# A turn of a fused attention stage: tail statistics, tail division and first half of the unit choice moved forward, first embedding half moved back

## The diff under test

Two uses of the bank list, `E0` and `UTt`, and the calls that belong to them, change places. On TensorE the first half of the embedding goes from behind the second maxima to behind the transposes `UT0`, `UT1` (and `UTt`, `KQt`, where there are any); the second scores go from between the two second projections to behind `UT0`; the transpose `UTt` of the tail goes from ahead of the tail maxima to behind `UT1`. On VectorE the addition of the first embedding half and the tail division follow the same order; the statistics of the next tail go from the end of the turn to ahead of the first rotation; the unit choice is split in two, and its first half goes there too. On GpSimd the root for the next tail goes forward with the statistics.

```diff
@@ -61,8 +61,8 @@
 CWIDTH = sum(CONSTS.values())
 
 
-STEADY = [("PV1", 4), ("PV2", 4), ("X", 1), ("V0", 1), ("QK0", 1), ("E0", 0), ("V1", 1), ("QK1", 1), ("UT0", 4), ("UT1", 4),
-          ("KQt0", "1"), ("KQt1", "1"), ("E1", 0), ("AT", 4), ("XTt", "0"), ("ATt", "8"), ("UTt", "7"), ("PV0", 3),
+STEADY = [("PV1", 4), ("PV2", 4), ("X", 1), ("V0", 1), ("QK0", 1), ("V1", 1), ("QK1", 1), ("UT0", 4), ("UT1", 4), ("UTt", "7"),
+          ("KQt0", "1"), ("KQt1", "1"), ("E0", 0), ("E1", 0), ("AT", 4), ("XTt", "0"), ("ATt", "8"), ("PV0", 3),
           ("QKt", "0"), ("KQ0", 1), ("KQ1", 1), ("RK", "12"), ("MT", 2), ("Vt", "0"), ("KQ2", 1), ("WO", 4), ("WOt", "8")]
 ROUNDS = [("M0", 2), ("S0", 3), ("M1", 2), ("S1", 3), ("M2", 2), ("T", 2), ("S2", 3)]
 TURNS = 4 * (NG - 1) + 12 + 1
@@ -672,24 +672,27 @@
                 if t.mid is not None:
                     have("KQ2", t.mid)
                     maxs(t.mid, 1)
-                if t.new is not None:
-                    embed(t.new, 0)
                 if t.pre is not None:
                     project("V1", t.pre, xnT, w_qkv, 1, slice(2 * D, 3 * D + NE))
-                if t.at is not None:
-                    scores(t.at, 1)
-                if t.pre is not None:
                     project("QK1", t.pre, xnT, w_qkv, 1, slice(0, 2 * D))
                 if t.fin is not None:
                     for j in range(JG):
                         have(f"PV{j}", t.fin)
                     turn_values("UT0", t.fin, Usb[t.fin % 2], tok(0))
+                if t.at is not None:
+                    scores(t.at, 1)
+                if t.fin is not None:
                     turn_values("UT1", t.fin, Usb[t.fin % 2], tok(1))
+                if t.tail[7] is not None:
+                    pe.wait_ge(usbt_copied, 4 * t.tail[7] + 4)
+                    turn_values("UTt", t.tail[7], UsbT, slice(0, P))
                 if t.tail[1] is not None:
                     g = t.tail[1]
                     pe.wait_ge(rrt_ready, g + 1)
                     turn_heads("KQt0", g, rrt, 1, range(0, 4))
                     turn_heads("KQt1", g, rrt, 1, range(4, 6))
+                if t.new is not None:
+                    embed(t.new, 0)
                 if t.mid is not None:
                     maxs(t.mid, 2)
                 if t.new is not None:
@@ -707,9 +710,6 @@
                 if t.tail[8] is not None and not t.hurried:
                     have("UTt", t.tail[8])
                     turn_tokens("ATt", t.tail[8], attt, 1)
-                if t.tail[7] is not None:
-                    pe.wait_ge(usbt_copied, 4 * t.tail[7] + 4)
-                    turn_values("UTt", t.tail[7], UsbT, slice(0, P))
                 if t.mid is not None:
                     maxs_tail(t.mid)
                 if t.at is not None:
@@ -959,6 +959,9 @@
                 if t.at is not None:
                     causal(t.at, 0)
                 send(t.t, 1)
+                if t.t % 4 == 3 and (t.t + 1) // 4 < NG:
+                    root(LN1T, (t.t + 1) // 4, 1)
+                    spread_tail((t.t + 1) // 4)
                 if t.t == 0:
                     root(LN1T, 0, 1)
                     spread_tail(0)
@@ -991,9 +994,6 @@
                     if n < 2:
                         pool.wait_ge(stage_set, 1)
                     prepare(pool, K, H, n)
-                if t.t % 4 == 3 and (t.t + 1) // 4 < NG:
-                    root(LN1T, (t.t + 1) // 4, 1)
-                    spread_tail((t.t + 1) // 4)
 
 
         @block.vector
@@ -1111,14 +1111,18 @@
                 then(dve.tensor_reduce(mx[:], lg, AX.X, ALU.max))
                 dve.tensor_tensor(z[:], lg, per_choice(mx[:]), ALU.subtract).then_inc(z_ready, 1)
 
-            def choose(u):
-
-                pmax, OH = K.pmax[:, cols(u), :], K.OH
+            def divide_choices(u):
+
+                pmax = K.pmax[:, cols(u), :]
                 dve.wait_ge(e_ready, u + 1)
                 then(dve.tensor_reduce(total[:], ez[:], AX.X, ALU.add))
                 then(dve.reciprocal(mx[:], total[:]))
                 then(dve.tensor_tensor(ez[:], ez[:], per_choice(mx[:]), ALU.mult))
                 then(dve.tensor_reduce(pmax, ez[:], AX.X, ALU.max))
+
+            def mark(u):
+
+                pmax, OH = K.pmax[:, cols(u), :], K.OH
                 then(dve.tensor_tensor(z[:], ez[:], per_choice(pmax), ALU.is_equal))
                 then(dve.tensor_tensor(z[:], z[:], order, ALU.mult))
                 then(dve.tensor_reduce(total[:], z[:], AX.X, ALU.max))
@@ -1219,19 +1223,17 @@
                     g = t.tail[9]
                     dve.wait_ge(g_emptied[bank("WOt", g)], nth("WOt", g))
                     aggr(LN2T, 1, stats(LN2T, 0, ht[g % 4][:]))
+                g = (t.t + 1) // 4
+                if t.t % 4 == 3 and g < NG:
+                    aggr(LN1T, 1, norm_tail(g))
+                if t.tail[11] is not None and not t.hurried:
+                    divide_choices(t.tail[11])
                 if t.pre is not None:
                     if t.pre:
                         dve.wait_ge(rr_ready, 2 * t.pre - 1)
                     rotate("QK0", t.pre, 0, ropeA[:, 0, :], ropeB[:, 0, :])
                 if t.mid is not None:
                     reduce_max(t.mid, 1)
-                if t.new is not None:
-                    b = t.new
-                    if b >= 8:
-
-                        dve.wait_ge(rows_out[b % 2], stored(b - 8))
-                    g = take("E0", b)
-                    emptied("E0", b, dve.tensor_tensor(h[b % 8][:, 0, :], g[:, 0:D], base[:, 0, :], ALU.add))
                 if t.pre is not None:
                     if t.pre:
                         dve.wait_ge(rr_ready, 2 * t.pre)
@@ -1243,6 +1245,18 @@
                         dve.wait_ge(g_filled[bank("AT", b - 1)], nth("AT", b - 1))
                     for k in range(2):
                         divide(f"UT{k}", b, k, att[:, k, :])
+                if t.tail[7] is not None:
+                    if t.tail[7]:
+
+                        dve.wait_ge(g_filled[bank("ATt", t.tail[7] - 1)], nth("ATt", t.tail[7] - 1))
+                    divide("UTt", t.tail[7], 2, attt[:])
+                if t.new is not None:
+                    b = t.new
+                    if b >= 8:
+
+                        dve.wait_ge(rows_out[b % 2], stored(b - 8))
+                    g = take("E0", b)
+                    emptied("E0", b, dve.tensor_tensor(h[b % 8][:, 0, :], g[:, 0:D], base[:, 0, :], ALU.add))
                 if t.mid is not None:
                     reduce_max(t.mid, 2)
                 if t.new is not None:
@@ -1281,15 +1295,12 @@
                     rotate("QKt", g, 2, ropeAt[:], ropeBt[:])
                 if t.hurried and t.tail[12] == NG - 2:
                     position(t.tail[12])
-                if t.tail[7] is not None:
-                    if t.tail[7]:
-
-                        dve.wait_ge(g_filled[bank("ATt", t.tail[7] - 1)], nth("ATt", t.tail[7] - 1))
-                    divide("UTt", t.tail[7], 2, attt[:])
                 if t.tail[10] is not None:
                     soften(t.tail[10])
                 if t.tail[11] is not None:
-                    choose(t.tail[11])
+                    if t.hurried:
+                        divide_choices(t.tail[11])
+                    mark(t.tail[11])
                 if t.new is not None:
                     b = t.new
                     if t.pre is not None:
@@ -1309,7 +1320,6 @@
                     dve.tensor_copy(woT[:], R[0:KC, 1, 0:4 * (KC + 1)].rearrange("p (j c e) -> p j c e", j=2, c=2)).then_inc(wo_copied, 1)
                 g = (t.t + 1) // 4
                 if t.t % 4 == 3 and g < NG:
-                    aggr(LN1T, 1, norm_tail(g))
                     scale_tail(g)
```

## What the kernel has to compute

```python
h = patches @ W_embed + b; h = concat(cls, h) + pos_embed      # 197 tokens
h = concat([h, txt], axis=1)                                   # 274 tokens x 192, 32 images
x = layernorm(h)
q, k = rope(x @ Wq + bq), rope(x @ Wk + bk); v = x @ Wv + bv
weights = softmax(causal(q @ k.T / 4))                         # 12 heads of 16
h = h + (weights @ v) @ Wo + bo
x = layernorm(h)
common choice = argmax softmax(x @ Wsc + bsc);  unique choice = argmax softmax(x @ Wsu + bsu)
dropped = rank of the token by probability within its common expert >= N / 4
out = h + ffn(common expert) + dropped * ffn(unique expert)    # 192 -> 768 -> 192
```

## Where the time went without the edit

| | before |
|---|---|
| median of 3 runs | 1292.92 us |
| profiled execution, its time | 1290.01 us |
| its span | 1287.9 us |
| PE busy | 1170.2 us, 91% |
| DVE busy | 854.1 us, 66% |
| ACT busy | 574.6 us, 45% |
| POOL busy | 638.6 us, 50% |
| mean granted clock of TensorE | 0.949 |

### Profiler output for the unedited kernel

How to read it: one execution, slowest core, us unless ns; L and a number is a source line. 1 busy time by engine, 2 the same in 40 slices (tenths; PEclk the granted TensorE clock), 3 DMA queues, 4 the chain that set the end, 5 groups by cost and what they waited for, 6 DMA issues and landing times. The chain is left out here.

```text
span 1287.9 us, 32465 instructions
## 1 busy us (share of the span) xinstructions
PE 1170.2 (91%) x12302; PEld 999.5 (78%) x12302; DVE 854.1 (66%) x1932; ACT 574.6 (45%) x1055; POOL 638.6 (50%) x1094
## 2 busy tenths in 40 slices
PE   5889999999999999999999998854999999999993
PEld 3667777778777877777787876644999999999993
DVE  5556767777776777777776777645997755554441
ACT  1134444444443444444543544333445555555540
POOL 4133334344653554553563454352633777764575
PEclk8899999999998999999998999776999999999997
DMA  6011121122321422322332221248776888977651
GB/s 204 21 42 37 48 72 48 49 61 83 114 64 60 128 78 60 115 98 59 103 112 59 81 94 55 64 153 331 247 259 228 242 258 271 290 236 255 222 186 32
DMA packets 84509, 168.01 MB, mean 130 GB/s; under 512 B 16590, under 2 KB 57845, under 8 KB 84352
## 3 DMA queue, kind: packets, MB, share of 16 engines
q1 hardware_dynamic: 70688, 139.90, 34.3%
q0 software_dynamic: 13664, 26.00, 5.6%
HBM read 123.85 MB, written 45.45 MB: 131 GB/s over the span
## 5 line engine op out<-in xcount | busy, mean ns | idle before, releaser
L1834 ACT ACTIVATE Gl<-h_ps,W 128x256 f32<-128x256 f32 x264 | 116.3, 474 | 174.0 <-PE h_ps L1744 165.9
L789 ACT ACTIVATE PT<-round_banks 128x1752 f32<-128x1752 f32 x96 | 156.6, 1631 | 77.6 <-PE round_banks L621 77.0
L926 POOL TENSOR_SCALAR_AFFINE_SELECT PT<-PT 128x512 f32<-128x512 f32 x192 | 117.8, 640 | 138.9 <-ACT PT L789 138.3
L1755 PE MATMUL y_ps<-W,Gl 128*128 128x192 f32 x1056 | 182.9, 328 | 0.0
L1755 PEld LDWEIGHTS y_ps<-W,Gl 128*128 128x128 f32 x1056 | 172.9, 191 | 0.0
L1744 PE MATMUL h_ps<-XH,Wh 128*128 128x256 f32 x528 | 149.1, 299 | 6.7 <-DVE Wl L1901 2.7
L523 PE MATMUL gen<-w_emb,xT 128*128 128x192 f32 (+1 forms) x768 | 145.5, 341 | 7.5 <-DMA ident<-in_ident_dram 7.5
L1744 PE MATMUL h_ps<-XH,Wl 128*128 128x256 f32 x528 | 141.8, 289 | 0.0
L523 PEld LDWEIGHTS gen<-w_emb,xT 128*128 128x128 f32 (+1 forms) x768 | 118.5, 172 | 22.8 <-DMA ident<-in_ident_dram 7.5
L621 PEld LDWEIGHTS round_banks<-QKT 32*128 32x128 f32 x2304 | 96.8, 190 | 43.9 <-issue 28.4
L621 PE MATMUL round_banks<-QKT 32*128 32x146 f32 (+2 forms) x2304 | 111.2, 321 | 20.6 <-DVE nm L1050 16.4
(11 more groups left out here) (281 smaller groups left out, 2412.0 us busy)
## 6 DMA issues: line engine op xcount, KB each, us to landing
W<-in_experts_dram SPq DMA_DIRECT2D x44, 771.0 KB, 5.4
W<-in_experts_dram SPq DMA_DIRECT2D x44, 672.0 KB
xT<-in_xT_dram SPq DMA_DIRECT2D x32, 591.0 KB, 4.7
X<-sorted_d SPq DMA_DIRECT2D x35, 386.0 KB, 5.8
stage<-rows_d SPq DMA_DIRECT2D x64, 192.0 KB
rows_d<-h SPq DMA_DIRECT2D x32, 192.0 KB, 4.0
out_dram<-h SPq DMA_DIRECT2D x32, 192.0 KB, 6.6
rows_d<-xn SPq DMA_DIRECT2D x32, 192.0 KB, 2.0
```

What stands on the lines that cost most here:

```text
L789: act.activation(PT[(JG * b + j) % 2][:], R[:, :, 0:438], ACT.Exp, scale=SCALE).then_inc(exps, 1)
L926: pool.affine_select(x[:, :, at:at + P], x[:, :, at:at + P], [[0, GH], [1, P]], ALU.is_ge, 0.0, base=0, channel_multiplier=-1)
L1755: mm = pe.matmul(y_ps[t.par][:, k * D:(k + 1) * D], Gl[t.par][:, f, k * P:(k + 1) * P], W[t.i][:, W2O + f * D:W2O + (f + 1) * D], start=(f ...
L1834: act.activation(Gl[t.par][:, f, :], h_ps[f % 3][:, 0:ROWS], ACT.Gelu, bias=W[t.i][:, B1O + f:B1O + f + 1]).then_inc(g_ready, 1)
```

## Timing with the edit

Change in run time: -3.2%.

| | before | after |
|---|---|---|
| median | 1293.43 us (1290.67 to 1295.65, 4 runs) | 1252.17 us (1250.74 to 1254.30, 4 runs) |
| ratio, 95% interval | | 0.9683 (0.966 to 0.9707) |
| profiled execution, time and span | 1290.01, 1287.9 us | 1252.01, 1249.9 us |
| PE busy, share of the span | 91% | 92% |
| DVE busy, share of the span | 66% | 69% |

The kernel is faster by 41.3 us, about 10 us more than the 31 us forecast. The profiled executions differ by 38.0 us.

A forecast was written before the change was run, and what follows sets the result against it. TensorE was taken to set the pace through the attention stage, idle for some 22 us of 700. From 1292.9 us, 21 of waits and 10 of clock came off, giving 1262; predicted 1263 us, range 1256 to 1275.

The forecast's parts named there:

- both terms of its sum: Whole kernel: 21 us from waits of TensorE that go, and another 10 us at most from the clock.
- The wait for the bank that the tail division emptied goes: TensorE's transpose of the maxima, one turn of four: seven waits of up to 1.1 us, 7.5 us in all, should go.
- The moved work fits into VectorE's idle time: VectorE: moved statistics and small steps, 1.6 us, fit in 1.75 us before the first projection; tail division in 2.09 us.
- 20 us of waits and 1 us of smaller ones: TensorE, attention stage: waits for first row maxima (12.7 us) and tail division's bank (7.5 us) go, plus 1 us smaller.
- 10 us at most from the clock: After two of seven stalls the clock is below full, losing 5.1 and 5.2 us; at most 10 us gained back.
- The clock falls because TensorE stood for 1.9 us: Both clock falls follow at once on TensorE's 1.9 us stall; without the stall neither is expected.
- The way to the other side: Second scores might wait 1 us in each of 32 turns, with clock falls: 40 us added, ending at 1302; held unlikely.

## Afterwards

### Why the gain was larger than predicted

The main cause of the 41.3 us is the place of one small instruction, the root (the inverse square root for the normalisation of the next tail tile). It stood on GpSimd behind the third causal mask, VectorE waited 2.14 us for it once in four turns, was late for the first row maxima of the next turn, and TensorE, which sets the pace, stood for 1.92 us. With the statistics and the root moved forward and nothing else, the kernel took 1265.2 us for 1292.7; with only these two put back in the changed kernel it took 1281.1 us, and the waits (2.51 us on VectorE, 1.91 us on TensorE) were back. The prediction named this chain, and both runs bear it out. What it had too small were both terms of its sum.

- **The wait for the bank that the tail division emptied goes.** Right: tail turns went from 24.01 to 22.83 us. With the division alone moved, the tail turn fell to 23.16 us and four turns became 0.76 us shorter, but the median stayed at 1292.2 us. Beside the moved root, and with nothing else, the division brought only 0.22 us more in four turns (2.20 against 1.98), as a new wait of 0.60 us for VectorE came in.
- **The moved work fits into VectorE's idle time.** Right for the statistics and half of the choice: of 1.75 us ahead of the first rotation 0.38 were left. The tail division was to fit in the 2.09 us ahead of the second rotation; this idle time went, with the second projection ahead of the embedding, and the division ran behind the others without a wait of its own.
- **20 us of waits and 1 us of smaller ones.** This is the first step that failed, in its size. It counted the waits of TensorE that the trace of the kernel before shows between 100 and 800 us: in four turns 3.16 us (1.92, 1.07 and 0.17). Four turns became 3.73 us shorter (98.53 to 94.80). Part of the rest is the new place of the first embedding half: with that and the second scores alone moved, four turns were 0.60 us shorter, of which 0.23 us in the plain turn, the shortest of the four (22.63 to 22.40). The rows of idle time held almost none of it, since the plain turn counts as busy for 22.62 of its 22.63 us. One wait of 1.2 us in the last turns, which the prediction laid to the root, went with the embedding's place too. Another 2.95 us came in the first 137 us, mostly outside the stretch counted. In the 28 turns after that the gain at full clock was 24.3 us.
- **10 us at most from the clock.** The mechanism was right, "at most" was the second step that failed. In the profiled execution of before, two turns took 31.9 us for 27.04, 9.8 us in all, and none did after. But this one execution was taken for the usual one: it took 1290.0 us at a mean granted clock of 0.949, and the median is 1293.4. In 25 runs beside the first experiments the kernel before took 1276.3 us at a mean granted clock of 0.960 and 1295.4 us at 0.941. An estimate from these and the 6 later ones: a straight line through the 31 runs gives 1278.7 us at 0.958, the clock of the changed kernel's profiled execution. By it some 15 of the 41.3 us go with the clock and some 27 with the rest, where the prediction had 10 and 21. The runs scatter by 2 us about that line.
- **The clock falls because TensorE stood for 1.9 us.** Borne out: in the kernels without that wait (the changed kernel; statistics forward alone; statistics and division forward) none of 18 steady turns had a low clock; in the four that had it the clock fell in two to four of six turns, and a wait of 1.7 us made by two idle reductions in the changed kernel brought it back in two turns (30.84 and 33.02 us). Behind the wait of 1.92 us at 388 us the granted clock of the kernel before was 0.50 from 390 to 398 us, where it had been 1.00 from 370 to 387. The Trainium skill, page "TensorE: Matmul & The Clock Gate", section "A second HAM failure mode: psum-queue depth-cycling", tells of another kernel in which frequent short idle times between groups of matmuls made the clock swing between its two levels. The swing is here too, but behind single waits of 1.9 us, one in four turns.
- **The way to the other side**, a new wait of the second scores in every turn, did not come: in the changed kernel they start at 547.70 us, and VectorE has read the maxima at 547.29. The margin of 0.4 us is thin, but TensorE shows no wait there.
- **The parts do not add.** Statistics and division forward together took 1262.6 us, and TensorE then waited 0.60 us in every fourth turn for VectorE, which had the whole unit choice still to do and whose scalings ran 0.61 us longer beside GpSimd's mask. The last 8 to 10 us came with the split of the choice and the embedding's place together; what each brings there was not tried.

### What to carry to other kernels

Where one engine is busy 97% of the time, follow each wait it still has back through the other engines to the instruction that stands in the wrong place of some queue; here it was a tiny root behind a mask on the least suspected engine, and moving it was worth two thirds of the gain. Count waits over the whole stage and compare turn lengths, not only idle rows. The Trainium skill, page "Perfetto Trace Analysis", section "Identifying the Most-Contended Engine", says that the matmul busy share is not a good measure of how close TensorE is to its limit. The trace agrees: a turn that was busy for 22.62 of 22.63 us still became 0.23 us shorter. A second wait hides behind the first, so test parts together as well as alone, and by turn lengths where the clock blurs the medians. Before a term of the clock is taken from one profiled execution, look at the mean granted clock of several runs.

### What the runs showed of the hardware

A single idle time of TensorE of 1.7 to 2.0 us within the steady stage was followed, in 14 of 30 cases in five kernels, by a stretch at half clock (1.2 GHz) that made the turn 1.7 to 6.5 us longer, mostly more than the wait itself. Waits of 1.07 us (statistics forward alone) and 0.60 us (statistics and division forward) were followed by none in the profiled executions. In the first turns, where other waits stand close by, one of 1.42 us was (with the division alone moved, at 98 us), and one of the same length in the kernel before was not.

How often the clock falls differs between executions of one kernel: with the wait, ten runs of the changed kernel with the root put back spanned 18.9 us (1276.4 to 1295.3), and without it four runs of the changed kernel spanned 3.6 us. Four runs with the wait made by idle reductions spanned only 3.2 us, so four runs do not show the spread.

Two VectorE scalings (`xn`, SBUF to SBUF, 128x192 each) took 0.66 to 0.67 us together, but 0.98 to 0.99 us in each of the twelve turns of the two runs with the tail division moved (alone, and with the statistics) in which they lay over GpSimd's mask of 128x512 for 0.85 us or more; in the steady ones the mask took 1.34 to 1.36 us there for 1.23. They took 1.34 to 1.36 us in every turn, eight in each kernel, in which they lay over a GpSimd operation on two 128x384 tiles. That the two engines slow each other is the likely reading; no run moved only the mask.
